# One stage in place of two: attention over chosen queries, its addition, normalisation and gate, three batches in flight

## The chip, the cores and the metric

The kernel is one program on one core of a Trainium2 chip. The metric is device time in microseconds (us), lower is better. A core has five engines that run side by side: TensorE (PE, matmuls and transposes through the PE array), VectorE (DVE), ScalarE (ACT), GpSimd (POOL) and SyncE (SP, here only an issuer of DMAs). They meet through semaphores. Each engine runs its own list of instructions in order, so an instruction that waits holds up all that stands behind it on that engine.

## The reference, cut to what matters

The whole model is two layers of attention and mixture of experts over x of 8 batches x 1024 rows x 256 columns. The change lies in the second half of the first attention and in the normalisation and router of the first mixture. Each of 16 heads attends with its 34 top-scoring queries only; all other rows of the head get the mean of V.

```python
Q_reduce = jnp.take_along_axis(Q, top_idx[..., None], axis=2)          # 34 queries a head
attn_scores = jnp.einsum('bhud,bhsd->bhus', Q_reduce, K) / scale
attn_probs = jax.nn.softmax(attn_scores, axis=-1)
context = jnp.einsum('bhus,bhsd->bhud', attn_probs, V)
V_mean = V.mean(axis=2, keepdims=True)
out = jnp.broadcast_to(V_mean, (batch, H, seq_len, HD))
out = out.at[b_idx, h_idx, top_idx].set(context)
attn = out.transpose(0, 2, 1, 3).reshape(batch, seq_len, d_model) @ Wo + bo
x = x + attn
xn = _layernorm(x)
probs = jax.nn.softmax(jnp.einsum('gsd,de->gse', xn, gate), axis=-1)   # 8 experts
```

## The kernel before

`two_layers` calls the stages one after the other: `constants`, `project_and_score`, `pick_queries`, `attend_selected`, `add_attention_and_gate`, `shared_ffn_and_choice`, `expert_ffn`, and then the second layer. Each stage is a block with its own program for each engine; a stage begins when all engines have left the one before. Nothing of one stage runs beside another.

`attend_selected` (L608, "stage d") runs over 8 batches in hardware loops. For a batch, PE projects K (four pieces of 512 columns, product L42) and V (four pieces) from the normalised x that lies in DRAM as two float16 parts. ACT writes K twice, as float32 and float16 (L773), POOL subtracts the two to get the low part (L874), and DVE writes V with its bias (L813). PE sums V over its rows with 8 float32 matmuls against ones (L719), ACT scales the sum (L777) and SP stores it to every row of `attn_rows` (L668). POOL gathers the chosen queries with six indirect DMAs (L869), DVE spreads them over the heads of a block with six multiplications by a mask (L820), PE turns them (L727). Then come six chunks of up to 102 rows (3 heads x 34 queries): scores S (L42, `scores(b, n)`), maximum and its negative on DVE (L798, L800), exponential on ACT (L760), eight transposes T (L741) copied out half by ACT (L789) and half by DVE (L834), the product with V, C (L751), and on DVE the division, mask and sum over heads (L837, L841, L848). POOL puts each chunk in `attn_rows` with an indirect DMA (L879). A batch starts when PE is through with the batch before.

`add_attention_and_gate` (L888, "stage e") runs over the same 8 batches. SP loads a batch of `attn_rows` and of x (L933, L934); POOL adds the bias `bo` to x (L958, eight additions). PE turns the attention rows, A (L987, 16 transposes; ACT copies, L1031), and multiplies by Wo, W (L1004, 32 instructions). DVE adds (L1070), takes statistics (L1074, L1077, L1079), ACT the square root (L1046), DVE sharpens the reciprocal (`sharpen_rstd`, L85) and normalises, N (L1091, eight instructions). PE turns the result, X (L987; ACT copies, L1039) and multiplies with the router's weights, G (L1017, 32 instructions). ACT writes the float16 part (L1043), POOL the low part (L966), DVE and ACT do the softmax over 8 experts (L1083 to L1104), POOL adds `b2` to x (L971). The kernel overlaps two batches by hand: `in_steps` lets `one(b, u, v)` do the first half of batch b and the second half of batch b - 1.

The order of work on each engine is the order in which the functions are written; there is no planner. PSUM (the accumulators) is full in stage e, and in stage d one bank, `bdp`, serves the turned queries.

Of the kernel before, what the change touches and what calls it, by code (L numbers as in the profile page):

```python
# [4 lines left out]
F32 = mybir.dt.float32  # L5
# [13 lines left out]
B = 8  # L19
# [588 lines left out]
def attend_selected(nc, g):  # L608


    NCH = 6
    HH = H // 2
    CH = [(n // 3, 3 * (n % 3), min(3, HH - 3 * (n % 3))) for n in range(NCH)]
    RM = 3 * TOP
    with ExitStack() as ctx:
# [4 lines left out]

# [5 lines left out]
        vm = sb("d_vm", [P, D])  # L626
# [8 lines left out]
        cr = sb("d_cr", [RM, NCH, HD])  # L635
        sc = [ctx.enter_context(nc.psum_tensor(f"d_sc{i}", [P, 2, 512], F32)) for i in range(2)]
        pt = ctx.enter_context(nc.psum_tensor("d_pt", [P, 2, 4, P], F32))
        bdp = ctx.enter_context(nc.psum_tensor("d_bdp", [P, 3, P], F32))
        cx = ctx.enter_context(nc.psum_tensor("d_cx", [P, P], F32))
        w_in, ws_hi, ws_lo, k_lo, bd_lo = (g.sem("d_" + n) for n in ("w_in", "ws_hi", "ws_lo", "k_lo", "bd_lo"))  # L640
        x_in = [g.sem(f"d_x_in{u}") for u in range(2)]
        (pj_ok, kt_ok, v_ok, vm_ok, vm_out, qg_in, e_ok, bdp_ok, bd_ok, sc_ok, mx_ok, nmx_ok, exp_ok, pt_ok,
         pTa_ok, pTb_ok, cx_ok, rinv_ok, cm_ok, cr_ok, put) = (g.sem("d_" + n) for n in (
             "pj", "kt", "v", "vm", "vm_out", "qg", "e", "bdp", "bd", "sc", "mx", "nmx", "exp", "pt",
             "pTa", "pTb", "cx", "rinv", "cm", "cr", "put"))
        mask1, mask2, mask3 = g.sem("d_mask1"), g.sem("d_mask2"), g.sem("d_mask3")
        x_b = g.xs.rearrange("(v u) i p c t -> v u i p c t", u=2)
        sel_b = g.sel_rows.rearrange("(v u r) a -> v u r a", u=2, r=H * TOP)
        out_b = g.attn_rows.rearrange("(b c p h) e -> b p c (h e)", b=B, p=P, h=H)
        with nc.allow_non_contiguous_dma(reason="bias columns and row numbers"), nc.Block() as block:  # L650
            @block.sync
            def _(sp):
                sp.dma_start(wk[:], split_load_w(g.Wk)).then_inc(w_in, 16)
# [3 lines left out]

                def load(v, u):
                    for i in range(2):
                        sp.dma_start(xs[u][i][:], x_b[v, u, i]).then_inc(x_in[u], 16)  # L660
                    for n, (hf, h0, nh) in enumerate(CH):
                        r0 = (hf * HH + h0) * TOP
                        sp.dma_start(idx[u][0:nh * TOP, n:n + 1],
                                     sel_b[v, u, r0:r0 + nh * TOP, :]).then_inc(x_in[u], 16)
# [17 lines left out]
            def _(pe):  # L682
                def scores(b, n):
                    hf, rows = CH[n][0], CH[n][2] * TOP
                    pe.wait_ge(bd_lo, b * NCH + n + 1)
                    if n == 0:
                        pe.wait_ge(k_lo, b * 2 + 2)
# [2037 lines left out]
```

## Time and profile before

| | us |
|---|---|
| runs: median of 3 (lowest to highest) | 3843.06 (3839.45 to 3847.08) |
| the profiled execution | 3830.1 |
| its span in the trace | 3828.1 |
| stage d and e together, from the first DMA issue of d to that of the next stage | 625.3 |

| engine | busy us | share of the span |
|---|---|---|
| PE | 3173.0 | 83% |
| DVE | 1859.1 | 49% |
| ACT | 1409.3 | 37% |
| POOL | 1160.1 | 30% |

The profile is one execution. A line of a group names the source line, the engine, the operation and out<-in, then how many, then busy time, mean duration in ns, and how long the engine had been idle before them and what ended that. A duration of one instruction is not its pace: matmuls and DVE instructions overlap at their ends, so that 24 matmuls of 379 ns take 5.3 us. The pace is read from the distance between starts. The column of the granted clock is the TensorE clock that was granted, 1.00 for 2.4 GHz and 0.50 for 1.2 GHz.

### The profile page before, as it was taken

What the parts mean: (1) busy time and instruction counts of PE and PEld (TensorE: products, weight loads), DVE (VectorE), ACT (ScalarE), POOL (GpSimd) and SP (SyncE); (2) the same over time, 40 slices, a digit from 0 to 9 for tenths busy, and PEclk for the clock granted to TensorE, in tenths of its full rate; (3) what the DMA queues carried; (4) which work ended last, traced back from release to release, by engine and by line L of the source; (5) the groups of instructions that cost most, each with busy time, mean ns of one, the idle gap of its engine ahead of it and who ended that gap; (6) DMA issues with size and microseconds to landing.
All of it is one profiled execution on the core that took longest, in us unless ns stands there. A gap on an engine that the chain in (4) does not pass through costs nothing. (4 is left out here: it accounts for less than half of the span.)

```text
span 3828.1 us, 56049 instructions
## 1 busy us (share of the span) xinstructions
PE 3173.0 (83%) x17860; PEld 2066.8 (54%) x17861; DVE 1859.1 (49%) x4389; ACT 1409.3 (37%) x2229; POOL 1160.1 (30%) x1250
## 2 busy tenths in 40 slices
PE   4777776888677799979995888889449999999998
PEld 2323321666566466656673666566335666666665
DVE  5555667455344576636653555565552222222222
ACT  4555565333333443335543433333051122221121
POOL 5222110333355100015552100110004555555454
PEclk7655555999876899989997999999669999999999
DMA  7644451111155322224432111110205545555553
GB/s 182 123 91 85 81 82 30 46 50 52 62 178 176 111 67 67 67 84 107 107 74 49 34 34 40 48 44 23 82 10 136 155 124 137 155 131 143 160 140 98
DMA packets 297725, 350.93 MB, mean 92 GB/s; under 512 B 48442, under 2 KB 235900, under 8 KB 297596
## 3 DMA queue, kind: packets, MB, share of 16 engines
q1 hardware_dynamic: 208380, 263.91, 23.6%
q0 software_dynamic: 47616, 59.84, 9.4%
q10 hardware_dynamic: 41600, 25.50, 2.2%
q8 instruction: 76, 1.25, 0.1%
q14 instruction: 53, 0.43, 0.0%
HBM read 235.20 MB, written 118.07 MB: 92 GB/s over the span
## 5 line engine op out<-in xcount | busy, mean ns | idle before, releaser
L2539 PE MATMUL k_h<-k_w,k_xT 128*128 x1280 | 578.2, 595 | 0.7 <-DVE k_xT L2606 0.7
L2614 DVE TENSOR_TENSOR k_it<-k_h,k_sl 128x512 f32<-128x512 f32 x160 | 110.7, 692 | 627.5 <-ACT k_sl L2586 627.5
L520 DVE TENSOR_REDUCE m_all<-b_ring 128x4 f32<-128x1024 f32 x256 | 299.6, 1214 | 199.8 <-PE b_ring L374 199.8
L374 PE MATMUL b_ring<-b_ks,b_qs 48*128 48x256 f16 x2048 | 265.0, 392 | 142.4 <-ACT b_ring L465 126.2
L2626 POOL DMA_INDIRECT out_dram<-k_y,k_di x160 | 256.9, 1606 | 337.2 <-DMA out_dram<-k_y,k_di 169.6
L2539 PEld LDWEIGHTS k_h<-k_w,k_xT 128*128 128x128 f32 x1280 | 231.7, 191 | 231.9 <-issue 231.8
L2524 PE MATMUL k_yp<-k_wo,k_iT 128*128 x1280 | 303.4, 380 | 0.9 <-ACT k_iT L2578 0.9
L2586 ACT ACTIVATE k_sl<-k_h 128x512 f32<-128x512 f32 x160 | 95.5, 597 | 463.5 <-PE k_h L2539 463.5
L465 ACT ACTIVATE b_ring<-b_ring 128x1024 f32<-128x1024 f32 x256 | 252.5, 1009 | 31.3 <-PE b_ring L374 21.4
L374 PEld LDWEIGHTS b_ring<-b_ks,b_qs 48*128 48x128 f16 x2048 | 86.1, 114 | 317.0 <-ACT b_ring L465 230.2
L2524 PEld LDWEIGHTS k_yp<-k_wo,k_iT 128*128 128x128 f32 x1280 | 231.0, 190 | 26.2 <-issue 1.6
L1573 POOL DMA_INDIRECT g_tk<-tab,g_eidx x64 | 78.1, 1221 | 472.7 <-DVE g_b1u L1685 455.6
L42 PE MATMUL s_hp<-s_xs,s_w1s 128*128 128x512 f16 x768 | 189.9, 386 | 16.5 <-DVE s_w1s L1470 16.5
L2481 POOL DMA_INDIRECT k_xg<-xn,k_si x160 | 161.7, 1011 | 136.5 <-POOL k_si L2479 130.6
L2578 ACT COPY k_iT<-k_ip 128x512 f32<-128x512 f32 x160 | 93.6, 585 | 296.3 <-PE k_ip L2530 296.3
L42 PE MATMUL s_yp<-s_w2s,s_hs 128*128 128x256 f16 x1536 | 186.6, 273 | 0.0
L1831 POOL TENSOR_TENSOR h_qs<-h_qkT,h_qs 128x512 f16<-128x512 f32 x32 | 37.0, 1156 | 482.0 <-ACT h_qs L2017 481.5
L42 PE MATMUL g_hp<-g_xs,g_w1s 128*128 128x512 f16 x768 | 170.1, 382 | 6.5 <-DVE g_w2s L1698 6.5
L42 PEld LDWEIGHTS s_yp<-s_w2s,s_hs 128*128 128x128 f16 x1536 | 149.5, 98 | 40.6
L42 PE MATMUL g_yp<-g_w2s,g_hs 128*128 128x256 f16 x1536 | 170.3, 273 | 0.0
L1342 ACT ACTIVATE s_h<-s_hp,s_b 128x512 f32<-128x512 f32 x128 | 88.0, 687 | 216.8 <-PE s_hp L42 208.8
L1950 PE MATMUL h_z<-h_v,h_pT 128*128 128x256 f32 x576 | 147.5, 405 | 20.9 <-DVE h_pT L2193 19.5
(377 smaller groups left out, 6062.6 us busy)
## 6 DMA issues: line engine op xcount, KB each, us to landing
k_w<-in_L_ffn_w_dram SPq DMA_DIRECT2D x128, 512.0 KB
k_wo<-in_L_ffn_wo_dram SPq DMA_DIRECT2D x64, 512.0 KB
g_w<-in_L_ffn_W_dram SPq DMA_DIRECT2D x16, 1024.0 KB
b_qs<-q SPq DMA_DIRECT2D x48, 256.0 KB, 11.9
a_xt<-in_L_attn_x_dram SPq DMA_DIRECT2D x8, 1024.0 KB, 5.9
xs<-a_xs SPq DMA_DIRECT2D x16, 512.0 KB, 4.6
q<-a_q SPq DMA_DIRECT2D x16, 512.0 KB, 3.7
q_rows<-a_qrow SPq DMA_DIRECT2D x8, 1024.0 KB, 4.4
```

Of the source, the lines that this page charges most:

```text
L42: ins = pe.matmul(out, left[i], right[j], start=first and r == 0, stop=last_ and r == len(parts) - 1)
L374: last = pe.matmul(out[:, par, UH * pair:UH * pair + UH], qs[u][rows, l0 + pair, P * c:P * c + P], ks[u][rows, l0 + pair, k0:k0 + UH], sta ...
L465: act.activation(flat(src), flat(src), ACT.Relu).then_inc(relu_ok, 1)
L520: dve.tensor_reduce(g.m_all[:, c, h0:h0 + 4].rearrange("p (i a) -> p a i", a=2), ring[i % RING][:].rearrange("p a (i t) -> p a i t", i=2), ...
L1950: last = pe.matmul(z[:, 0:D], pT[:, c, :], v_[:, c, :], start=(c == 0), stop=(c == n))
L2481: pool.indirect_dma_start(out=xg[u][:], out_offset=None, in_=g.xn3, in_offset=bass.IndirectOffsetOnAxis(ap=si[u][:], axis=0)).then_inc(x_i ...
L2524: last = pe.matmul(yp[u % 2][:], iT[:, k, :], wo[:, place, k, :], start=(k == 0), stop=(k == MC - 1))
L2539: last = pe.matmul(h[u % 2][:, m, :], xT[u % 2][:, k, :], w01[:, place, m, k, :], start=(k == 0), stop=(k == DC - 1))
L2578: act.copy(iT[:].rearrange("p a b -> p (a b)"), ip[:].rearrange("p a b -> p (a b)")).then_inc(iT_ok, 1)
L2586: act.activation(sl[:], h[u % 2][:, 0, :], ACT.Silu).then_inc(sl_ok, 1)
L2614: dve.tensor_tensor(it[u % 2][:], h[u % 2][:, 1, :], sl[:], ALU.mult).then_inc(it_ok, 1)
L2626: pool.indirect_dma_start(out=g.out, in_=y[:], in_offset=None, compute_op=ALU.add, out_offset=bass.IndirectOffsetOnAxis(ap=di[:], axis=0), ...
```

## The change

The two functions become one, `attend_and_gate`. It works in ten periods p = 0 to 9. In period p, batch p is attended (K Y V M B S T C), batch p - 1 gets its addition and statistics (A W R), and batch p - 2 is normalised and gated (N X G H P). The order of these units is written out for PE, ACT and DVE, and by hand in SP's and POOL's loops; all is unrolled, with no hardware loop. Eight batches and two periods more.

The semaphores are cleared and all engines meet once more before the stage. The sum of V goes over the eight row blocks on DVE first (`vsum`), and PE then needs one matmul in place of eight. `bdp` and the four `pj` banks and `gt` go: the turned queries and the turned x share `pt` with the turned probabilities, and A, W and G share the single bank `tp`, which is why W1 waits for the addition of W0, A2 for that of W1, and so on. PE waits for all of Wo, gate, bo and b2 (`wo_in`) before its first matmul; SP issues them behind both loads of x. ACT no longer issues DMAs; SP issues all of them in one order. A batch's attention is loaded back when its scatters have landed (`put`).

```diff
+    LAG = {**{k: 0 for k in "KYVMBSTC"}, **{k: 1 for k in "AWR"}, **{k: 2 for k in "NXGPH"}}
+    def units(order):
+        return [(kind, p - LAG[kind], int(n)) for p in range(B + 2) for kind, n in order.split() if 0 <= p - LAG[kind] < B]
+    PE_ORDER = units("K0 K1 K2 K3 V0 X0 V1 X1 V2 X2 V3 X3 M0 G0 B0 S0 A0 S1 A1 T0 S2 W0 C0 T1 S3 W1 C1 T2 A2 S4 C2 T3 A3 S5 C3 "
+                     "T4 W2 C4 T5 W3 C5")
+    ACT_ORDER = units("K0 K1 K2 K3 X0 X1 X2 X3 M0 B0 A0 S0 A1 S1 T0 P0 S2 T1 H0 S3 T2 A2 S4 T3 A3 S5 T4 H1 T5 R0")
+    DVE_ORDER = units("N0 Y0 N1 N2 N3 V0 V1 V2 V3 G0 B0 S0 S1 T0 P1 S2 W0 C0 T1 S3 W1 C1 T2 S4 C2 T3 S5 C3 T4 W2 C4 T5 W3 R0 C5")
...
+                load(0)
+                load(1)
+                load_x(0)
+                load_x(1)
+                sp.dma_start(wo[:], split_load_w(g.Wo)).then_inc(wo_in, 16)
...
+                for p in range(B + 2):
+                    e, f = p - 1, p - 2
+                    if 0 <= e < B:
+                        sp.wait_ge(put, 16 * NCH * (e + 1))
...
+                        sp.dma_start(a_[e % 2][:], attn[e]).then_inc(a_in[e % 2], 16)
...
+                for p in range(B + 2):
+                    e, f = p - 1, p - 2
+                    if p < B:
+                        key_low(p)
+                    if 0 <= e < B:
+                        add_bo(e)
+                    if f >= 0:
+                        add_b2(f)
+                    if p + 1 < B:
+                        gather(p + 1)
+                    if p < B:
+                        scatter(p, range(3))
+                    if f >= 0:
+                        x_low(f)
+                    if p < B:
+                        scatter(p, range(3, NCH))
...
+                def mean(b):
+                    pe.wait_ge(vs_ok, b + 1)
+                    pe.matmul(sc[0][:, 0, 0:D], g.ones[:], vsum[:], start=True, stop=True).then_inc(m_pj, 1)
...
+                def turn_normed(f, n):
+                    if n == 0:
+                        pe.wait_ge(xn_ok, f + 1)
...
+                pe.wait_ge(ws_lo, 2)
+                pe.wait_ge(wo_in, 64)
+                for kind, b, n in PE_ORDER:
...
+                    if n == 3:
+                        dve.wait_ge(v_ok, 4 * b + 4)
+                        dve.tensor_reduce(vsum[:], v_[:].rearrange("p c d -> p d c"), AX.X, ALU.add).then_inc(vs_ok, 1)
...
-        attend_selected(nc, g)
-        add_attention_and_gate(nc, g)
+
+        nc.clear_and_free_semaphores(sems)
+        sems.clear()
+        nc.all_engine_barrier()
+        g.passed = sem("passed0")
+        attend_and_gate(nc, g)
```

In the new DVE units, `masked` is Y (six multiplications, L820 before), `normed(f, q)` is N (N0 sharpens the reciprocal and does two of the eight normalisations, N1 to N3 do two each; only the last of N3 raises `xn_ok`). The other units do what the lines named above did.

## Rows read from the trace of the kernel before

**Rows 1.** The page's second section: the clock granted to TensorE, in 40 slices

```profile
PEclk7655555999876899989997999999669999999999
```

**Rows 2.** Views of d_vm and e_std: one instruction for each batch, with first and last start

```profile
L777 ACT ACTIVATE d_vm<-d_sc x8: 383/383/384, 678.0 to 995.1; 128x256 f32<-128x256 f32 x8
...
L1046 ACT ACTIVATE e_std<-e_var x8: 208/208/209, 1064.4 to 1252.9; 128x8 f32<-128x8 f32 x8
```

**Rows 3.** Windows: stretch, length, busy PE, PEld, DVE, ACT, POOL, clock, DMA, GB/s

```profile
835.00:880.00 45.00, 38.16 (x280) 29.78 (x279) 23.81 (x53) 17.07 (x34) 17.24 (x14) 1.00 0.16 48
...
1100.00:1150.00 50.00, 38.18 (x184) 32.80 (x184) 22.07 (x73) 18.06 (x26) 25.73 (x30) 0.70 0.53 184
```

**Rows 4.** Timeline, start and length in us: the ends of the two stages and a cleared barrier

```profile
649.73 0.39 SPq L653 DMA_DIRECT2D d_wk<-in_L_attn_Wk_dram  x1
...
660.38 7.77 PE L42 MATMUL d_sc<-d_xs,d_wks 128*128 128x512 f16 x24 [34.26 <-DMA d_idx<-sel_rows]
...
1040.87 3.13 SPq L934 DMA_DIRECT2D e_xin<-in_L_attn_x_dram  x1
...
1275.02 0.38 SPq L1207 DMA_DIRECT2D s_w<-in_L_ffn_Ws_dram  x1
...
2059.72 1.55 POOL L1585 DMA_INDIRECT x<-g_y,g_eidx  x1 [0.31 <-issue]
2068.37 0.38 SPq L1811 DMA_DIRECT2D h_w_rows<-in_L_attn_Wq_dram  x1
```

**Rows 5.** Timeline of PE through one batch of stage d

```profile
817.61 2.79 PE L42 MATMUL d_sc<-d_ks,d_bd 128*102 128x512 f16 x12
...
823.89 1.91 PE L751 MATMUL d_cx<-d_v,d_pT 128*102 128x128 f32 x16
825.64 0.87 PE L741 MATMUL d_pt<-ident,d_pm 102*128 102x102 f32 x8
...
843.33 5.34 PE L42 MATMUL d_sc<-d_xs,d_wks 128*128 128x512 f16 x24
848.51 5.40 PE L42 MATMUL d_sc<-d_wvs,d_xs 128*128 128x256 f16 x48
```

**Rows 6.** Stage e on PE at full clock: windows and one line of the timeline

```profile
1160.00:1164.00 4.00, 4.00 (x19) 3.47 (x19) 1.38 (x2) 0.00 (x0) 1.44 (x3) 0.97 0.00 0
...
1164.74 1.04 PE L987 MATMUL e_tp<-ident,e_xn 128*128 128x128 f32 x8
...
1169.00:1170.00 1.00, 1.00 (x12) 1.00 (x11) 0.34 (x4) 0.98 (x2) 0.06 (x1) 1.00 1.07 382
```

**Rows 7.** Timeline of DVE: 2048 elements a partition; eight normalisations with POOL idle

```profile
1282.59 2.29 DVE L1470 SCALAR_TENSOR_TENSOR s_w1s<-s_w,s_w1s 128x2048 f16<-128x2048 f32 x1 [12.34 <-ACT s_w1s L1330]
...
1147.74 2.67 DVE L1091 TENSOR_SCALAR e_xn<-e_x,e_mv,e_rstd 128x256 f32<-128x256 f32 x8
```

**Rows 8.** Timeline: DVE instructions without (first) and beside POOL's subtractions

```profile
674.04 1.28 DVE L820 TENSOR_TENSOR d_e<-d_qg,d_mask 102x128 f32<-102x128 f32 x6
...
810.20 4.22 POOL L874 TENSOR_TENSOR d_ks<-d_kT,d_ks 128x1024 f16<-128x1024 f32 x2
...
811.67 3.91 DVE L820 TENSOR_TENSOR d_e<-d_qg,d_mask 102x128 f32<-102x128 f32 x6 [1.67 <-DMA d_qg<-q_rows,d_idx]
...
2108.38 5.04 POOL L1831 TENSOR_TENSOR h_ks<-h_qkT,h_ks 128x512 f16<-128x512 f32 x4
...
2109.59 5.59 DVE L2081 TENSOR_SCALAR h_xn<-h_x,h_mv,h_rstd 128x256 f32<-128x256 f32 x8
```

**Rows 9.** Windows around a boundary of two batches in stage d

```profile
720.00:725.00 5.00, 1.93 (x10) 1.16 (x9) 2.93 (x9) 1.06 (x6) 1.20 (x1) 0.83 0.58 194
725.00:730.00 5.00, 4.91 (x12) 2.09 (x10) 2.00 (x6) 1.50 (x5) 0.00 (x0) 0.50 0.05 16
```

**Rows 10.** DMA issues: size, median us from issue to landing

```profile
e_attn<-attn_rows SPq DMA_DIRECT2D x8, 1024.0 KB, 5.7
...
attn_rows<-d_cr,d_idx POOLq DMA_INDIRECT x48, 2.3
```

More of the change, by code:

```diff
@@ L625, in attend_selected @@
         kT, v_ = sb("d_kT", [P, DC, S]), sb("d_v", [P, ST, D])
-        vm = sb("d_vm", [P, D])
+        vsum, vm = sb("d_vsum", [P, D]), sb("d_vm", [P, D])
         qg = sb("d_qg", [RM, NCH, HD])
@@ L639, in attend_selected @@
         cx = ctx.enter_context(nc.psum_tensor("d_cx", [P, P], F32))
[L640 to L645, printed above, removed]
+        pj = tp[:].rearrange("p a b -> p (a b)").rearrange("p (c d) -> p c d", c=2)
@@ new lines, in add_bo, with add_b2 @@
+                def add_bo(e):
+                    pool.wait_ge(xr_in[e % 2], 16 * (e // 2) + 16)
+                    for c in range(ST):
+                        last = pool.tensor_tensor(x_[e % 2][:, c, :], x_[e % 2][:, c, :], bo_row[:], ALU.add)
+                    last.then_inc(xb_ok, 1)
+                def add_b2(f):
+                    pool.wait_ge(xn_ok, f + 1)
+                    for c in range(ST):
+                        last = pool.tensor_tensor(x1[f % 2][:, c, :], x1[f % 2][:, c, :], b2_row[:], ALU.add)
+                    last.then_inc(xb2_ok, 1)
@@ new lines, in context @@
+                def context(b, n):
+                    hf, rows = CH[n][0], ROWS[n]
+                    pe.wait_ge(pTa_ok, NCH * b + n + 1)
+                    pe.wait_ge(pTb_ok, NCH * b + n + 1)
+                    if NCH * b + n:
+                        pe.wait_ge(cm_ok, NCH * b + n)
+                    for c in range(ST):
+                        last = pe.matmul(cx[0:rows, :], pT[:, c, 0:rows], v_[:, c, P * hf:P * hf + P],
+                                         start=(c == 0), stop=(c == ST - 1))
+                    last.then_inc(cx_ok, 1)
@@ new lines, in project @@
+                def project(e, n):
+                    if n % 2 == 0:
+                        pe.wait_ge(at_ok, 4 * e + n + 2)
+                    else:
+                        pe.wait_ge(x1_ok, 4 * e + n)
+                    for a in range(2):
+                        c = 2 * n + a
+                        for k in range(DC):
+                            last = pe.matmul(pj[:, a, :], aT[:, k, P * c:P * c + P], wo[:, k, :], start=(k == 0), stop=(k == DC - 1))
+                    last.then_inc(pj_ok, 1)
@@ new lines, in _ @@
+                for kind, b, n in ACT_ORDER:
+                    if kind == "K":
+                        keys(b, n)
+                    elif kind == "M":
+                        mean(b)
+                    elif kind == "B":
+                        queries(b)
+                    elif kind == "S":
+                        scores(b, n)
+                    elif kind == "T":
+                        turn(b, n)
+                    elif kind == "A":
+                        turn_attn(b, n)
+                    elif kind == "R":
+                        root(b)
+                    elif kind == "X":
+                        turn_normed(b, n)
+                    elif kind == "H":
+                        normed_high(b, n)
+                    elif kind == "P" and n == 0:
+                        gate_exp(b)
```

788 lines of the change are left out of this document (382 added, 406 removed).

## The prediction

> **What bounds the kernel now.** I read the granted clock by slices first [rows 1], then the pace of each stage [rows 2], then who is busy in each [rows 3], and last the timelines. Stage d starts a batch every (995.1 - 678.0) / 7 = 45.3 us, stage e every (1252.9 - 1064.4) / 7 = 26.9 us. In d PE is busy 38.2 of 45 us at full clock and everyone else half the time or less; in e PE is busy 38.2 of 50 us, but at a clock of 0.70. So a batch costs 72.2 us in two places that never overlap, and both are chains through PE with holes in them. From the first DMA issue of d to the first of the stage behind e it is 1275.0 - 649.7 = 625.3 us [rows 4]. Only this stretch changes; what stands before and behind has the same instructions.
>
> **What PE has to do for one batch, at full clock.** From starts, not durations: K 5.2 (843.33 to 848.51), V 5.3; a pair of scores 2.8, so S 1.3 a chunk and 7.8 in all; C 1.75 (823.89 to 825.64), 10.6 in all; T about 0.7, 4.2 in all [rows 5]. The transposes of queries, B, are six of the kind that go eight to 0.9: 0.8 with their issue. For W, 19 instructions in 4.0 us give 0.21 each, 32 make 6.8; A and X are 16 transposes each, eight in 1.04 less overlap, 1.9 and 1.9; G is 10.5 a us between the two windows that I weigh, 32 make 3.1 [rows 6]. The eight matmuls of the sum took about 3.7 us; the one that stays is two instructions, 0.5. Sum: 5.2 + 5.3 + 0.5 + 0.8 + 7.8 + 4.2 + 10.6 + 1.9 + 6.8 + 1.9 + 3.1 = 48.1 us. This is the floor of a full period, 24 us under 72.2. The windows scaled to a batch give DVE 23.8 + 22.1 x 26.9 / 50 = 35.7 us, ACT 26.9 and POOL 31.1 [rows 3], so none is the bound by its sum; what they can do is make PE wait.
>
> **From S0 to the end of C5.** Before, this took 843.33 - 817.61 = 25.7 us, of which some 3.1 are holes (PE work 22.6) [rows 5]. A and W add 1.9 + 6.8 = 8.7 us. They fill the hole before T0 and those of the last two chunks, 2.4 us together, and add none: W1 waits for an addition of 0.7 us on DVE but S3 and C0 lie between. So 25.7 + 8.7 - 2.4 = 32.0 us. POOL's part of it is hidden: six scatters follow their chunks.
>
> **The head of a period, without X and G (p = 0 and 1).** K and V 10.5; then DVE's last write of V 0.7 and the new sum over row blocks. No row shows that reduction; a pass over 2048 elements took 2.3 us [rows 7], and a reduction over 1024 took 1.2, so 2.3, with bounds 2.2 and 3. PE stands still for these 3.1 us. Then 0.5, B 0.8, and the two copies of the turned queries 1.1: 16.0 us. Before, the head was 45.3 - 25.7 = 19.6. So p = 0 takes 16.0 + 25.7 = 41.7, and p = 1 16.0 + 32.0 = 48.0.
>
> **The head of a full period (p = 2 to 7), where the case is decided.** X0 stands second behind V0 and waits for `xn_ok`, which N3 raises. Count from the start of K0. DVE has behind it W3 and statistics, R0 (var ready at 1.5), C5 to 2.4, then N0 with the sharpening to 3.9. Then Y, 1.3, then N1 to N3, 6 x 0.33 = 2.0 [rows 7, 8]. If nothing disturbs them `xn_ok` comes at 7.2, X0 would have been due at 6.5, and the hole is 0.7 us. The head is then 7.2 + X and V1 to V3 5.8 + 3.1 - 0.2 + 0.5 + G 3.1 + B and copies 1.7 = 21.2, the period 53.2.
>
> But POOL's additions fall just here: K's low part starts when K1 is written, 4.5, and runs to 6.6; its second half from 7.1 to 9.2; then add_bo, eight in a row, to 14.9. The trace shows what that does: while POOL ran its two subtractions, six Y took 3.91 us instead of 1.28, and eight normalisations took 5.59 us beside POOL against 2.67 without [rows 7, 8]. Y therefore is half caught by the first (4.5 to 6.6), squeezes its rest into the gap, and the six N wait to 9.2 and then go about 0.63 each between POOL's additions: 9.2 + 3.8 = 13.0. X0 waits 6.5 us, the head is 27.0, the period 59.0.
>
> The Trainium skill, page "SBUF — State Buffer", section "Who interferes with whom", says that the port pair that VectorE and GpSimd share is held for one whole instruction and that the loser blocks. By that rule a normalisation gets in after each addition of POOL, which is the 13.0 above. The trace agrees for h_xn, but not for Y: the six ended at 815.6, 1.2 us after POOL's second instruction, so that nearly all of them had let both go by, the boundary at 812.3 too [rows 8]. If N too waited until POOL's whole run is over, X0 would be at 14.9 + 2.0 = 16.9 and the period 63.
>
> Clock: in d, after a stretch of 5 us with 1.9 us of PE work, the clock fell to 0.50 for nearly 7 us [rows 9]; 6.5 us of standstill at X0 will do the same, and 6.8 us at 0.50 lose 3.4 us of work. Part of it lies beside the wait for the sum of V. I take 1.5, bounds 0 and 3.4. The period is 60.5; its ends are 53.2 and 63 + 3.4, say 66.5. Six make 363 us.
>
> **The start.** Before, PE began 660.4 - 649.7 = 10.7 us after the first issue, on the row numbers of batch 0 [rows 4]. Now it also waits for `wo_in`, issued behind load(1), both x and Wo: two issues for x cost 1.2 us if the queue is free and 6.9 if it is full as at 1040.87 [rows 4], four more 2.0, landing some 5. That is 8 to 14 us later; I take 11. The barrier with cleared semaphores: after the last scatter (2061.3, landing 3.9) the next stage began 3.2 us later [rows 4]; an ordinary end takes about 1, so 2 us more. Start 10.7 + 11 + 2 = 24.
>
> **The tail (p = 8 and 9).** Nothing is left to hide chains. The last scatter is issued 3.8 us after C5, lands in 2.3, the load of it lands 5.7 later [rows 10], 12.0 with its issue; N, X and G of batch 6 take until 16, so it is covered. A and W through one bank, each piece waiting for a copy of 0.6 or an addition of 0.7, at low clock: 18.5, to 34.5; statistics and root 2.0; sharpening 0.9 and N 2.7: 40. X 4.5, G 4.8, softmax 0.8, then the two float16 copies 2.0, which ACT did beside G before and which now stand behind the exponential, the low part 4.2, the store 3.9, the boundary 1: 61 us, bounds 52 and 65.
>
> **Sum.** 24 + 41.7 + 48.0 + 363 + 61 = 537.7, and 2.4 for a clock dip in p = 1: 540 us against 625.3. That is 85 us less. The profiled execution took 3830.1 and would become 3745; the median of the runs lies 13 above it, so I take 3843 - 85 = 3758 us. The two overlapped stages save 24 us a batch on PE's floor; 12 of these go into waits inside the period.
>
> **The edits with one answer.** ACT's two DMA issues for a batch go to SP: 0.4 us each on an engine with nothing to compute, though SP's order now matters. SP waits first for `put` and then issues the load of the next batch and x, both needed a period later. `mean`'s store stands behind x1's store, and this behind POOL's add_b2, 20 us into the period; the scatters want it at about 38. A0 wants the attention at 28, and it is there at 12. If that cover went, A0 would wait and S1 and all behind it with it. Table loads of ACT (1.28 us) fall in its waits.
>
> **The rivals.**
>
> DVE slips through (25%): N is hardly held because POOL starts K's low part later or the turns fall well. For: the gap between POOL's two halves, where Y's rest fits. Against: of the eight batches' Y seven took 3.8 to 4.0 us like the one shown, and only the first, with POOL idle, 1.28 [rows 8]. Period 53.2, no dip, tail 55: 24 + 41.7 + 48 + 319 + 55 = 488, 137 less, 3706.
>
> The longer lock (13%): N waits for the whole run of add_bo, each period has a full dip. Period 66.5, tail 64: 24 + 42 + 52 + 399 + 64 = 581, 44 less, 3799.
>
> The overlap doesn't come (7%): the waits through the single bank `tp` (A2 behind W1's addition, W behind copies) put e's chain end to end with d's. Against: between each pair lie S, T and C units of 1.3 to 1.8 us. Period 42 + 27 = 69, then 24 + 42 + 55 + 414 + 62 = 597, 28 less, 3815.
>
> Slower than before (6%): the clock. Every us of PE work at 1.2 GHz costs one more us. If each full period had the clock of stage e, 0.70 [rows 3], its 48 us become 69, and with 11 us of waits 80: 24 + 44 + 62 + 480 + 66 = 676, 51 more, 3894. It decides from a period of 74.7, which is 14 us more than mine: when a third of PE's work goes at half clock. For: e, with 5 us holes, had it at 0.70 in spite of busy PE. Against: d, whose batches have a boundary like the one of 5 us with little work too, had 0.9 in the slices that lie wholly in it [rows 1], and a period has one long hole in 60 us.
>
> **How the numbers follow.** My forecast has 47%, and 2% lie elsewhere. The range takes in the first three rivals in most of their width: 3690 to 3812. A difference under 0.2%, 8 us, can't be told from none. Faster 0.91, same 0.03, slower 0.06.
>
> **What the profile after would show.** Starts of d_vm 60 us apart (rival 53, 66, 69, 80). The longest wait of PE in a period is X0 for DVE's xn, about 6 us, and the second the matmul of the sum behind the reduction, 3 us. Y and N beside POOL's additions mean more than 0.5 us each. The clock falls once a period. The first matmul comes 24 us after the first issue, on a weight or bias DMA. I am wrong if another wait is longer than these, above all at A0 (the put and load chain), at S0 (K's low part or B), or if the clock falls twice.

## The result and the profile after

The changed kernel took 3806.32 us (median of 4 runs, 3799.33 to 3809.43) against 3845.07 (4 runs, 3839.45 to 3847.44) of the kernel before on the same chip: ratio 0.9899, interval 0.988 to 0.9917. It is faster by 38.8 us, less than half of the 85 that I forecast. The profiled execution of after took 3807.9 us, its span is 3806.1; that of before took 3830.1, so between the two profiles only 22.2 us lie. The kernel before took 3830.1 and 3832.0 us in its two profiled executions but 3840 to 3845 in the medians of its other runs, and no profile shows one of those; the changed kernel has no such difference. So where the table below gives back 33.9 us outside the stage, the medians give back only 56.1 - 38.8 = 17.3.

The first reading is a table by stage, each length taken from the starts of the first DMA issue or the first matmul of a stage. It has to sum to the difference of the spans.

| stretch, us | before | after | difference |
|---|---|---|---|
| up to the first issue of the changed stage | 649.7 | 653.0 | +3.3 |
| d and e, or the merged stage | 625.3 | 569.2 | -56.1 |
| shared and expert networks of the first mixture | 793.4 | 790.4 | -3.0 |
| second layer up to its mixture | 801.0 | 804.4 | +3.4 |
| second mixture, first to last start of `k_h` | 941.4 | 971.8 | +30.4 |
| the end | 17.3 | 17.3 | 0 |

So two things went another way than forecast: the stage gained 56 and not 85, and a stage whose source nobody touched took back up to 30 between these two executions. The second row of `k_h` is line for line the same code as the first (views of the tile, before and after; the two numbers behind the durations are first and last start):

```profile
L2539 PE MATMUL k_h<-k_w,k_xT x1280: 592/592/1214, 2869.4 to 3810.8; 128*128 x183
```

```profile
L2632 PE MATMUL k_h<-k_w,k_xT x1280: 592/592/1215, 2817.0 to 3788.8; 128*128 x183
```

Now inside the merged stage. The clock by slices, which answers [rows 1], and d_vm, which answers [rows 2] (page and tile view of after):

```profile
PEclk8565555898986999989997999998579999999999
...
L983 ACT ACTIVATE d_vm<-d_sc x8: 384/384/386, 695.3 to 1111.1; 128x256 f32<-128x256 f32 x8
```

Batches come every (1111.1 - 695.3) / 7 = 59.4 us in the mean of short and full periods, where d and e together had 72.2. The timeline of PE at the start of the stage and through the head of one full period:

```profile
676.64 2.72 PE L42 MATMUL d_sc<-d_xs,d_wks 128*128 128x512 f16 x6 [47.93 <-DMA e_b_row<-in_L_ffn_bs_dram]
...
837.72 5.34 PE L42 MATMUL d_sc<-d_xs,d_wks 128*128 128x512 f16 x24
842.90 1.47 PE L42 MATMUL d_sc<-d_wvs,d_xs 128*128 128x256 f16 x12
846.84 0.66 PE L896 MATMUL d_pt<-ident,e_xn 128*128 128x128 f32 x4 [2.46 <-DVE e_xn L1147]
...
852.14 0.60 PE L896 MATMUL d_pt<-ident,e_xn 128*128 128x128 f32 x4
856.77 1.22 PE L840 MATMUL d_sc<-d_vsum,ones 128*128 128x256 f32 x2 [4.03 <-DVE d_vsum L1077]
857.78 6.83 PE L936 MATMUL e_tp<-e_gate,e_xnT 128*128 128x8 f32 x32
864.47 1.15 PE L852 MATMUL d_pt<-ident,d_e 102*128 102x102 f32 x6
866.00 2.80 PE L42 MATMUL d_sc<-d_ks,d_bd 128*102 128x512 f16 x6 [0.38 <-DVE d_bd L1083]
```

The number in brackets is the time PE stood before the group, and what ended it. PE stands twice, 2.5 us at X0 and 4.0 us at the matmul of the sum, and G behind it takes 6.83 us where I had counted 3.1. The windows over the same period say why (length; busy PE, PEld, DVE, ACT, POOL; clock; DMA share; GB/s):

```profile
844.00:855.00 11.00, 6.27 (x56) 5.34 (x53) 7.40 (x15) 2.72 (x5) 10.65 (x12) 1.00 1.01 325
855.00:869.00 14.00, 11.85 (x48) 10.13 (x49) 3.38 (x10) 1.28 (x5) 11.33 (x13) 0.52 0.64 193
869.00:900.00 31.00, 29.54 (x221) 25.71 (x220) 20.31 (x48) 16.32 (x27) 8.58 (x6) 0.99 0.05 10
```

For 14 us the granted clock is at its lower level, 1.2 GHz, and PE is busy in 11.9 of them: 11.85 x 0.48 = 5.7 us of work lost in this stretch. Each of the six full periods has one like it, and three of them (p = 2, 4 and 6) a second, shorter one ahead of it, 3.4 us right behind the hole of X0 (784.0 to 787.4 in p = 2). These three take 64.2 us and the others 62.3 to 62.4. 773.54 to 1152.9 is 379.4 us, 63.2 a period. DVE and POOL in the same head:

```profile
841.63 3.22 DVE L1063 TENSOR_TENSOR d_e<-d_qg,d_mask 102x128 f32<-102x128 f32 x6
844.78 2.01 DVE L1147 TENSOR_SCALAR e_xn<-e_x,e_mv,e_rstd 128x256 f32<-128x256 f32 x6
...
L1077 DVE TENSOR_REDUCE d_vsum<-d_v x8: 3593/3651/3659, 690.4 to 1106.1; 128x256 f32<-128x2048 f32 x8
```

```profile
841.87 2.23 POOL L757 TENSOR_TENSOR d_ks<-d_kT,d_ks 128x1024 f16<-128x1024 f32 x1 [0.57 <-ACT d_ks L976]
844.45 4.33 POOL L757 TENSOR_TENSOR d_ks<-d_kT,d_ks 128x1024 f16<-128x1024 f32 x1 [0.35 <-ACT d_ks L976]
```

The tail, from the end of the last C5 (1152.9) to the next stage (1222.2), is 69.3 us. Two lines of it:

```profile
1155.88 5.94 DVE L1147 TENSOR_SCALAR e_xn<-e_x,e_mv,e_rstd 128x256 f32<-128x256 f32 x8
1156.55 5.85 POOL L770 TENSOR_TENSOR e_xin<-e_xin,e_bo_row 128x256 f32<-128x256 f32 x8
```

### The profile page after: what moved, and what is told of

Read it like the earlier page. It is cut to its first block and busy times, and to the rows that moved or that the text cites. A ratio compares the mean times of both kernels' runs of the same rounds, so it can differ in the third digit from the quotient of the medians.

```text
span 3806.1 us, 54936 instructions
## 1 busy us (share of the span) xinstructions
PE 3158.9 (83%) x17748; PEld 2060.1 (54%) x17749; DVE 1877.4 (49%) x4397; ACT 1398.1 (37%) x2204; POOL 1174.5 (31%) x1250
## 5 line engine op out<-in xcount | busy, mean ns | idle before, releaser
L2617 PE MATMUL k_yp<-k_wo,k_iT 128*128 x1280 | 311.3, 387 | 0.9 <-ACT k_iT L2671 0.9
```

The lines of the kernel that those rows point to most:

```text
L2617: last = pe.matmul(yp[u % 2][:], iT[:, k, :], wo[:, place, k, :], start=(k == 0), stop=(k == MC - 1))
```

## The experiments

Diffs are against the changed kernel, or against the kernel before where the name begins with `before` or ends with `unrolled`, or with `pad` in it. "Stage" is the merged stage (569.2 in after, 625.3 for d and e in before). I compare stages rather than spans, since what stands ahead of the change was 20 us shorter in four of the twenty profiled executions, whichever kernel ran. A stage's length comes from one execution of each kernel. A low stretch is one in which the granted clock is at 1.2 GHz.

**gate_first.** G covers DVE's reduction.

```diff
-    PE_ORDER = units("... V3 X3 M0 G0 B0 S0 ...
+    PE_ORDER = units("... V3 X3 G0 M0 B0 S0 ...
```

> The changed kernel with G0 ahead of M0 in PE's order, so that the router's product stands in the hole in which PE waits for the sum of V. In the changed kernel's trace the wait is 4.03 us, the clock falls in it to 0.50 and stays there for 12 us, and G takes 6.8 us in place of 3.1. Theory (the hole behind the sum of V costs twice, by its length and by the clock): the wait shrinks to about 1 us, the clock stays at 1.00, a full period goes from 63.2 to about 56.5 us, the kernel loses 6 x 6.7 = 40 us. Rival A (the clock falls for the wait of X0 before it, and would fall anyway): only the length goes, 3 us a period, 18 us. Rival B (another chain ends the period, as POOL's or the scatters): less than 6 us in all.

Measured: 3765.1 us, ratio to before 0.9796 (0.9748 to 0.9843); stage 538.0, 31.2 less than after; a full period is 57.9 us, 5.4 less. My theory asked for 6.7 and rival A for 3. The same place on PE, and the window of its slow clock:

```profile
843.27 0.66 PE L896 MATMUL d_pt<-ident,e_xn 128*128 128x128 f32 x4 [2.47 <-DVE e_xn L1147]
...
849.84 4.89 PE L936 MATMUL e_tp<-e_gate,e_xnT 128*128 128x8 f32 x32 [0.67 <-ACT e_xnT L1019]
854.59 1.20 PE L840 MATMUL d_sc<-d_vsum,ones 128*128 128x256 f32 x2
```

```profile
852.00:863.00 11.00, 10.62 (x42) 7.75 (x42) 4.12 (x12) 3.49 (x8) 9.61 (x12) 0.53 0.67 214
```

The hole of 4.0 us before the sum matmul is gone, a new one of 0.7 stands before G, which waits for X's last copy, G lost 1.9 us, and the long low stretch is 10 us (four periods) or 7 us (two) in place of 14. So the hole cost more than its length: in a full period PE stands 3.6 us less, and the low clock costs 1.9 us less.

**y_last.** DVE normalises first and spreads the queries behind it.

```diff
-    DVE_ORDER = units("N0 Y0 N1 N2 N3 V0 ...
+    DVE_ORDER = units("N0 N1 N2 N3 Y0 V0 ...
```

> The changed kernel with Y0 behind N3 in DVE's order, so that X0 waits for eight normalisations only and not for the six multiplications too. In the changed kernel's trace X0 waits 2.46 us and the six Y take 3.2 us beside POOL's first subtraction. Theory (Y beside POOL's subtraction is what X0 waits for): X0's wait goes to 0, 2.5 us a period earlier, 15 us in all, if Y is over before DVE has to write V; Y then meets POOL's second subtraction and some additions and V0 on DVE comes 2 us late, which costs PE nothing since V's banks are not reused before M0. Rival (the sum of V ends the head anyway: DVE's last write of V moves to the same place): the wait before M0 grows by what X0's wait lost, and the kernel changes by less than 5 us.

Measured: 3808.71 us, 0.9907 (0.9874 to 0.9939); stage 576.1, 6.9 longer. The gain did not come, since what waits for POOL moved with the order:

```profile
838.91 7.51 DVE L1147 TENSOR_SCALAR e_xn<-e_x,e_mv,e_rstd 128x256 f32<-128x256 f32 x8
840.12 2.16 POOL L757 TENSOR_TENSOR d_ks<-d_kT,d_ks 128x1024 f16<-128x1024 f32 x1 [0.56 <-ACT d_ks L976]
```

Here the eight normalisations took 7.5 us beside POOL's two subtractions, and X0's wait grew from 2.5 to 3.9 us. In after the six came through in 2.0 and POOL's second subtraction took 4.33 instead of 2.1. In both kernels POOL arrives in the middle of a run of DVE: at 840.12 in y_last and at 841.87 in after it got in behind one instruction, at 844.45 in after it stood through six normalisations. What decides between the two stays open. Neither the theory nor the rival has X0's wait grow; the hole before the sum stayed at 4.0 us, and the second, shorter low stretch now comes in all six full periods.

**late_wo.** The wait for Wo, gate, bo and b2 stands where they are used.

```diff
                 pe.wait_ge(ws_lo, 2)
-                pe.wait_ge(wo_in, 64)
...
                 def project(e, n):
+                    if e == 0 and n == 0:
+                        pe.wait_ge(wo_in, 64)
```

The same is done on POOL, at its first bias addition.

> The changed kernel with the wait for Wo, the router's weights and both bias rows taken from PE's start and from POOL's, and put in front of the first W and the first addition of bo. PE then starts on the row numbers of batch 0. Theory: the first matmul comes at 663.5 in place of 676.6 (the first issue is at 653.0, and 10.7 us was the distance before), 13 us earlier, all of it on the path: 13 us less. Rival (the later DMAs fill the queue and the gathers of batch 0 land later, or the second load is what batch 1 waits for): less than 6 us less.

Measured: 3775.94 us, 0.9846 (0.9796 to 0.9896); stage 559.5, 9.7 less. PE began 11.0 us after the first issue instead of 23.6:

```profile
642.20 3.15 PE L42 MATMUL d_sc<-d_xs,d_wks 128*128 128x512 f16 x7 [35.70 <-DMA d_idx<-sel_rows]
```

The term of 11 us for `wo_in` is borne out, with 12.6; the 2 us for the barrier are not seen (below). The 9.7 us of the stage lie between my 13 and the rival's 6: PE began 12.6 us sooner, but p = 0 grew from 46.7 to 50.3 us.

**before_again.** The kernel before, once more, for the second mixture.

> The kernel before, once more, for its trace alone. In the two traces so far the second mixture at the end, which the change does not touch, took 940.9 us from its first to its last matmul in the kernel before and 971.4 in the changed one, which eats 30 of the 56 us that the merged stage saved. Theory A (the time of that mixture varies from execution to execution by some 15 us either way with the landing of its DMAs, and the trace of before was a lucky one): this trace shows another value, 950 to 960. Theory B (the change makes it slower, by addresses or by code that lies elsewhere): this trace shows 941 within 5 us, and every variant of the changed kernel shows 965 or more.

Measured: second mixture 941.8 us (941.4 before), stage 621.8. So the 941 in the trace of before was not a single lucky execution. But theory B, in its words 965 or more in every variant, missed too: the variants of the changed kernel took 952 to 972 us. And the other runs of the kernel before are some 10 us longer in the median than these two profiled ones, so 941 need not be its usual value.

**sum_in_steps.** Three additions as the blocks of V come and a last small one, in place of the reduction.

```diff
-                        dve.tensor_reduce(vsum[:], v_[:].rearrange("p c d -> p d c"), AX.X, ALU.add).then_inc(vs_ok, 1)
+                        first = v_[:, 0:2, :] if n == 1 else vt[:]
+                        dve.tensor_tensor(vt[:], first, v_[:, 2 * n:2 * n + 2, :], ALU.add).then_inc(vt_ok, 1)
+                    if n == 3:
+                        dve.wait_ge(vt_ok, 3 * b + 3)
+                        dve.tensor_tensor(vsum[:], vt[:, 0, :], vt[:, 1, :], ALU.add).then_inc(vs_ok, 1)
```

> The sum of V over its row blocks is taken in steps as the blocks come (three additions of 512 columns a partition, one of 256) instead of one reduction behind the last; everything else as in the changed kernel. The reduction took 3.65 us and made a hole of 4.0 us before the matmul of the sum; behind V3 there would now stand one addition of 512 columns and one of 256, some 1.0 us, so a hole near 1.5. Theory 'length': the hole costs only its length: 2.5 us a batch, 8 x 2.5 = 20, stage 549, time 3786. Theory 'length and clock': G and the sum matmul no longer stand in a stretch that falls to half clock so early; 2 us a full period on top, stage 537, time 3774. Rival: DVE, which now works between the V's, delays what follows; the hole stays over 3 us and the time at 3806.

Measured: 3776.3 us, 0.9848 (0.9807 to 0.989); stage 554.7, 14.5 less. In the full periods the hole is 2.4 to 2.5 us instead of 4.0, so 1.6 a batch, 12.8 for eight: the gain is hardly more than that length. G still took 6.83 us, and the low stretches are as long as in after, 92 us in the six full periods. Here a shorter hole behind which the clock still fell gave back its length and nothing else; gate_first, which filled it, gave more.

**x_after_v.** As sum_in_steps, and X stands behind V3.

```diff
-    "... V0 X0 V1 X1 V2 X2 V3 X3 M0 G0 ...
+    "... V0 V1 V2 V3 X0 X1 X2 X3 M0 G0 ...
```

> As sum_in_steps, and PE turns the normalised rows (X) behind V3 and not between the V's, so that X0 is due 5.3 us later than the normalisation was ready (2.5 us late before) and its four transposes cover DVE's last additions for the sum. No hole over 1 us should be left between K0 and S0. Theory 'the holes make the clock fall': with both gone the clock stays at 1.00 through the period, and a full period takes 48.1 + what S to C lose in small waits, 51 to 53 us against 63: stage 569 - 8 x 4 - 6 x 6 = 500 (490 to 510), time 3737. Rival 'the clock falls anyway' (at the small holes or by the stretch of narrow matmuls of G and B): a stretch of some 10 us at 0.50 stays in each period, period 57, stage 532, time 3770.

Measured: 3766.28 us, 0.982 (0.9777 to 0.9862); stage 536.4, the rival's numbers (532, 3770) and not mine. The wait of X0 is gone, as meant, but my 500 was wrong: the four values on DVE now queue behind N, and the additions beside POOL took 1.2 to 1.3 us instead of 0.7, so the sum matmul waited 3.3 us. The clock fell right behind that hole, from 904 to 917, and G took 6.83 there (6.4 to 6.8 in the six). I had counted a hole as closed without following the queue of the engine that closes it.

**no_holes.** As x_after_v with `G0` ahead of `M0`.

> As x_after_v, where DVE's backlog still left 3.3 us before the matmul of the sum and the clock fell once a period; now PE also multiplies by the router's weights (G, 3.1 us at full clock) ahead of that matmul. Between K0 and S0 no hole over 1 us should be left. Theory 'holes make the clock fall': the granted clock stays at 1.00 through the period, G takes 3.1 to 3.3 us and not 6.8, a full period 51 to 53 us; stage 536.4 - 8 x 3 (hole) - 6 x 5 (clock) = 482 (475 to 495), time 3715. Rival 'the clock falls by the narrow matmuls of G and B': G still takes 5 to 7 us; stage 512, time 3745.

Measured: 3741.41 us, 0.9757 (0.9721 to 0.9792); stage 507.3, 61.9 less than after. By stage and time that is the rival (512, 3745) and not the theory (482, 3715). K0 of p = 2 stands at 764.40 and of p = 7 at 1035.13, so a full period is 54.1 us. One head of a period:

```profile
885.88 1.14 PE L898 MATMUL d_pt<-ident,e_xn 128*128 128x128 f32 x8 [0.24 <-ACT e_xnT L1021]
887.69 3.74 PE L938 MATMUL e_tp<-e_gate,e_xnT 128*128 128x8 f32 x32 [0.68 <-ACT e_xnT L1021]
891.29 0.68 PE L842 MATMUL d_sc<-d_vsum,ones 128*128 128x256 f32 x2
```

No hole over 0.7 us is left in this head, and the clock is at 0.50 for some 4 us in this period (891 to 895), 7 us in four others (943 to 950 in the next) and 10 in p = 2 (779 to 789), where after had 14 and more. Over the full periods (windows of after, then of no_holes, whose six periods go from 764.4 to 1089.1):

```profile
773.50:1152.70 379.20, 330.07 (x2136) 271.06 (x2135) 223.17 (x553) 150.79 (x270) 201.41 (x185) 0.88 0.37 114
```

```profile
774.00:1087.00 313.00, 297.25 (x2058) 243.14 (x2056) 215.94 (x535) 144.04 (x261) 202.96 (x182) 0.93 0.43 134
```

PE stands still for 16 us where it was 49. The holes brought the larger part: a full period is 54.1 us, near the theory's 51 to 53, and G takes 3.7 to 5.8 us in place of 6.8. But a dip is left in every full period without any long hole, at G and B, so the rival is right for a part. What brings the rest of the dip stays open.

**no_holes_late_wo.** Both edits.

> As no_holes, and the wait for Wo, gate, bo and b2 stands at the first W on PE and the first bias addition on POOL (as in late_wo, where PE began 12.6 us earlier and the stage was 9.7 us shorter). The two edits touch different places, so they should add: 10 to 12 us less than no_holes. Rival: they overlap (the start is hidden by something that now bounds p = 0 and 1), less than 5 us.

Measured: 3728.64 us, 0.9699 (0.9649 to 0.975); stage 501.9, 5.4 less than no_holes: near the rival. PE began 11.0 us sooner, but p = 0 became 7.1 us longer, by a wait at the sum matmul of batch 0:

```profile
675.98 1.30 DVE L1067 TENSOR_TENSOR d_e<-d_qg,d_mask 102x128 f32<-102x128 f32 x6 [13.63 <-DMA d_qg<-q_rows,d_idx]
```

```profile
682.37 1.22 PE L843 MATMUL d_sc<-d_vsum,ones 128*128 128x256 f32 x2 [6.72 <-DVE d_vsum L1087]
```

DVE's Y0 stands ahead of V0 and waits for the gathered queries; DVE had done nothing for 13.6 us, with V0 ready behind it. A start that is earlier on one engine meets the next latest input.

**before_unrolled**: the kernel before with the hardware loops of d and e written out (`with pe.Fori(0, B // 2) as v:` becomes `for v in range(B // 2):`, and so on each engine). **before_cleared**: the kernel before with only the cleared semaphores and the meeting of the engines ahead of d.

> The kernel before with the hardware loops of stages d and e written out (same instructions, same order, no overlap of the two). Two questions. First, what do loops cost there: with none the stretch of 625 becomes 610 to 620 (a turn's end costs below 1 us an engine), or stays. Second, the second mixture, which nobody touched and which took 941 us before and 957 to 972 in the changed kernels, where it sits in loops far behind: theory 'place of code' (so many more instructions ahead of it move its loops) expects 957 or more here; theory 'semaphores' or 'queues' expects 941.

> The kernel before with only the clearing of the semaphores and the meeting of all engines ahead of stage d. It costs 2 us there by my sum. Theory 'semaphores' for the second mixture: other semaphore numbers and one clear more make it 957 or more; theories 'place of code' and 'queues' expect 941.

Measured: before_unrolled 3846.51 us, 1.0008 (0.9986 to 1.0031); stage 624.2, so the loops cost nothing that shows there; second mixture 959.1, 17 more than in the profile of before. The ten runs bear out only a part of that: their median is 4 us above that of the kernel before, and the interval ends at 12. before_cleared: stage 624.8, against 625.3 and 621.8, so the clearing costs less than two executions differ; second mixture 942.8. So, in profiled executions, it goes with the code written out ahead and not with the semaphores. **pool_unrolled** and **others_unrolled** split the engines, then **pe_unrolled**, **act_unrolled** and **dve_unrolled**.

> The kernel before with the hardware loop of stage d written out on POOL alone. Writing out the loops of all engines left the stretch of 625 us as it was (624.2) and made the untouched second mixture 959.1 us in place of 941 to 943. Theory 'it is POOL's code' (the second mixture hangs on POOL's gathers and scatters): 955 or more here, and 943 in others_unrolled. Rival 'another engine's code': 943 here and 955 or more there. Both near 950: several engines add up.

> The kernel before with the hardware loops of stages d and e written out on PE, ACT, DVE and SP, and POOL's left. The other half of the question of pool_unrolled: 943 us in the second mixture if it is POOL's code, 955 or more if it is another engine's.

> The kernel before with the hardware loops of stages d and e written out on PE alone. Written out on PE, ACT, DVE and SP together they made the untouched second mixture 967.7 us in place of 941 to 943, on POOL alone 945.6. Theory 'PE's code' (PE has the most instructions, and the second mixture waits on PE's chain): 957 or more here, 941 to 946 in act_unrolled and dve_unrolled. Rival 'all add up': each of the three between 945 and 955.

> As pe_unrolled, on ACT alone. Theory 'PE's code': second mixture 941 to 946 us. Rivals: 957 or more if it is ACT's code, 945 to 955 if all add up.

> As pe_unrolled, on DVE alone. Theory 'PE's code': second mixture 941 to 946 us. Rivals: 957 or more if it is DVE's code, 945 to 955 if all add up.

| written out | second mixture, us | late tiles |
|---|---|---|
| nothing (before, before_again) | 941.4, 941.8 | 12, 12 |
| POOL | 945.6 | 14 |
| DVE | 944.4 | 12 |
| ACT | 950.9 | 11 |
| PE | 965.5 | 21 |
| PE, ACT, DVE, SP | 967.7 | 26 |
| all | 959.1 | 23 |
| after | 971.8 | 28 |

POOL, my theory, fell: 945.6 and 967.7 the other way round. It is mostly PE's code, though ACT's 950.9 lies above the 941 to 946 that I expected; each value is of one execution. A tile of the second mixture takes PE 5.82 us, and all but a few do so in every kernel; "late" is one that took over 5.9, counted from the starts of `k_ip` of the 160 tiles. Kernels with PE's code written out have 21 or more of them, all others 16 or fewer. What ends the waits of late tiles is a gather (views of the waits, before and then pe_unrolled):

```profile
PE k_xp L2517 <- DMA k_xg<-xn,k_si: 16.9, 11, 8.8
```

```profile
PE k_xp L2517 <- DMA k_xg<-xn,k_si: 34.4, 18, 8.7
```

The gathers themselves land later: from issue to landing they take 3.2 to 3.4 us in the median over the second mixture where PE's loops stand, and 3.4 to 3.6 in the kernels with PE's code written out, the merged ones among them. The loading of code beside them is no likely cause: in the whole second mixture the instruction queues moved 2 packets in pe_unrolled and 3 at most in before and after.

**pe_pad_40** and **pe_pad_2500**: the kernel before with 40, or 2500, waits on PE at the end of e for a semaphore that is there.

```diff
+                for _ in range(40):
+                    pe.wait_ge(w_in, 64)
```

> The kernel before with 40 waits more on PE at the end of stage e, all for a semaphore that is long there (no work, some 40 instructions more in PE's program). Writing out PE's loops, some thousands of instructions more ahead of the second mixture, made that 965.5 us in place of 941 to 943. Theory 'it is where PE's code lies' (a shift of its loops against some boundary): a small shift can do it, so the second mixture may move by 5 us or more here too. Theory 'it is how much PE's code there is': 941 to 943 here, 955 or more in pe_pad_2500. Rival 'it is neither, but the timing with which the written-out stages leave PE and the DMA queues': 941 to 943 in both.

> As pe_pad_40 with 2500 waits. Stage e ends later by what they take on PE, 30 to 130 us, which is no matter here. 'How much code': second mixture 955 us or more. 'Where': anything between 941 and 970. 'Neither': 941 to 943.

Measured: second mixture 949.2 with 40 waits and 942.9 with 2500 (stage 624.5 and 754.8). So it isn't the mere amount of PE's instructions: 2500 moved it by 1 us. The 8 us with 40 of them lie mostly in three tiles of over 8 us, as do the 9 of act_unrolled, where before has one such tile; that can be the place of the code or the luck of one execution. How PE's code delays a gather that POOL issues stays open.

**five_edits**: no_holes_late_wo, with ACT's two copies ahead of the exponential in p = 8 and 9, and the last bias addition of POOL one period earlier.

```diff
+    ACT_ORDER += units("X0 X1 X2 X3 H0 H1 A0 A1 P0 A2 A3 R0", range(B, B + 2))
...
+                    if p == B - 1:
+                        add_bo(p)
```

> As no_holes_late_wo (stage 501.9, time 3729), with two edits to the tail, the last two periods: ACT writes the two float16 copies ahead of the softmax's exponential and not behind it, and POOL adds bo to the last batch of x one period earlier, so that it doesn't run beside DVE's normalisation. In the tail that normalisation took 5.9 us beside POOL (2.7 undisturbed), and the copies stood 2.0 us in the last chain. Theory: 3.2 + 2.0 = 5 us less, stage 497, time 3724. Rival: the bias addition of the last batch, now in the middle of period 7 beside DVE's maxima, holds up the chain of scores there and costs what the tail gains: stage 502. The second mixture is expected anywhere between 945 and 972, since PE's code is as long as in the changed kernel.

Measured: 3724.8 us, 0.9698 (0.9671 to 0.9724); stage 491.3, 10.6 less than no_holes_late_wo, twice what I expected. The normalisation, beside nothing now:

```profile
1090.40 2.88 DVE L1160 TENSOR_SCALAR e_xn<-e_x,e_mv,e_rstd 128x256 f32<-128x256 f32 x8
```

It took 2.9 instead of 5.9, and G behind it 4.53 instead of 6.99; the copies stand in G's time, off the last chain. It has the lowest median of all, though only 4 us under no_holes_late_wo, and the runs of the two overlap. Against before, the stage fell from 625.3 to 491.3 us, and the second mixture, 960.6, took 19 of that back between the profiles.

## Why the forecast was wrong

**By its own steps, in the profile of after.**

| step | forecast | measured | by |
|---|---|---|---|
| start | 24 | 23.6 | -0.4 |
| p0 | 41.7 | 46.7 | +5.0 |
| p1, with a dip | 50.4 | 50.2 | -0.2 |
| six full periods | 363 | 379.4 | +16.4 |
| tail | 61 | 69.3 | +8.3 |
| stage | 540 | 569.2 | +29 |
| the rest of the kernel | 0 | +33.9 | +33.9 |

The rest of the kernel: 22.2 gained between the profiles, where the stage gave 56.1. Of the 33.9 the second mixture has 30.4. By the medians the rest is 17.3 and not 33.9, and where the difference lies no profile shows.

The measured 3806 us and 569 of the stage lie nearest to the rival of the longer lock (3799, 581), but that is chance: normalisation never waited for the whole run of additions.

**What held.** The floor and the overlap. The clock record and PE's busy time divide a full period (from K0 of p = 2 to the end of p = 7, by six) into PE standing still, what the low clock costs (half of the time in which PE is busy at 1.2 GHz), and the rest, which is PE's work at full clock (forecast: 59.0 without the clock, less 48.1, is 10.9 of standstill):

| us a full period | length | PE stands | cost of the low clock | rest |
|---|---|---|---|---|
| forecast | 60.5 | 10.9 | 1.5 | 48.1 |
| after | 63.3 | 8.2 | 7.1 | 48.0 |
| y_last | 65.0 | 9.7 | 7.3 | 48.0 |
| sum_in_steps | 61.5 | 6.1 | 7.4 | 48.0 |
| x_after_v | 59.0 | 5.3 | 5.6 | 48.1 |
| gate_first | 57.9 | 4.6 | 5.2 | 48.2 |
| no_holes | 54.1 | 2.6 | 3.2 | 48.3 |

So the sum of PE's work was right in every kernel. The first matmul at 24. That X0 would wait for DVE's normalisation and that the matmul of the sum would wait too, though the order of the two was wrong: the longer is that of the sum, 4.0 against 2.5. That nothing at A0 or S0 was late. That the clock falls once a period held in three full periods; in the other three it fell twice, which the prediction had named as a sign of being wrong. The rival of the overlap that doesn't come is out, and so is the one slower than before.

**The wait at X0, 6.5 us forecast, 2.5 measured.** I let POOL win every time the two meet. The six Y beside the first subtraction took 3.22 us, not the 3.9 of [rows 8] and more; the six N then ran at their free pace, 2.01 (0.33 each, where I had asked for over 0.5), and it was POOL that stood, 4.33 for a subtraction of 2.1. POOL's instruction began at 844.45 and cannot have run before 846.7 if it needs its 2.1: it stood through all six. y_last shows N at 7.5 beside the same instructions of POOL, in another order. The add_bo run, which my 13.0 rested on, began only after N was through. The rule of the Trainium skill, page "SBUF — State Buffer", section "Who interferes with whom", gives the ports to the one that issues first, for one whole instruction. By that rule POOL would have come in behind one normalisation of 0.33 us; the row disagrees, as that of Y did in my prediction. The same trace agrees at 841.87, where POOL did come in behind one multiplication. So neither the rule nor its contrary could be counted on here. By this alone the forecast erred to the high side, by 4.0 us a period; the 25% of "DVE slips through" were nearer than my forecast on this step.

**The clock, 1.5 us a period forecast with 3.4 as its bound, 7.1 measured.** This is the step that failed most: 5.6 us in each of six periods, 34 us. That the stage missed by 29 only is luck, since the wait at X0 erred the other way by 24. I took [rows 9], one stretch of 5 us with little work and 7 us at 0.50 behind it, as the price of one hole. Here two holes of 2.5 and 4.0 us lie 6 to 7.5 us apart, and the low stretch was 14 us long with PE busy in it, with 3.4 us more in half of the periods, so the bound from [rows 9] was no bound. The runs show the link: 4 us less hole, 7 to 10 us low (gate_first); no hole over 0.7 in the head, 3 to 10 us low (no_holes). Not all of G's 6.83 us is the clock's: its 32 matmuls took 3.6 us at full clock (887.69 to 891.29 in no_holes), where I had 3.1.

**The reduction, 2.3 us with bounds of 2.2 and 3, measured 3.65.** It lies outside its bounds, with POOL idle too (3.59 at 690.4). I priced it by a pass that reads 2048 elements in their order [rows 7]; this one reads every 256th. The three additions and the small one do the same sum in 3 x 0.69 + 0.46 = 2.5 us. I did not run a reduction over contiguous elements, so that it is the stride is argued, not shown. The hole was 4.0 to 4.5 us instead of 3.1.

**T0, nothing forecast, 1.0 to 1.5 us measured.** I had the hole before T0 as filled and ACT's table loads as hidden in its waits. Here one is not: ACT copies A0, loads a table from 870.19 to 871.48, while the maximum is ready at 870.25, and only then computes the exponential for which T0 waits 1.46 us.

The full period, from the table: 60.5 - 2.7 (10.9 to 8.2 of standstill) + 5.6 (the clock) = 63.4, 0.1 from the measured one.

**p0, +5.0.** PE came from a standstill, and K took 7.8 instead of 5.2 and S 3.8 instead of 2.8 at the low clock, the reduction 1.3 more. I had priced the first period at full clock without a row for it, though [rows 4] had the same K at 7.77.

**The tail, +8.3.** I noted that POOL's addition holds the normalisation for the full periods and left it out where it did hold it: 5.94 instead of 2.7. The clock then was low, with G at 7.0 in the last period where I had 4.8. These are 5.4 of the 8.3 us. five_edits took both away, moved ACT's copies too, and 10.6 us went with them.

**"Only this stretch changes."** This sentence failed. Same source is not same place in the program: over nine kernels with the merged stage the second mixture took 952.2 to 971.8 us, in the mean 963.2, against 941.4 to 949.2 in the five executions in which no loop was written out. That is some 20 us in the profiles, and 17.3 for the whole rest by the medians, a fifth of the 85, and no row of the stage could have shown it. The cause is open beyond its tie to PE's code.

## What to carry to other kernels

Price a hole on PE by its length plus what the clock loses behind it, and fill it with work that is ready before making it shorter: exchanging two units of PE's order took 31 us off the stage, where the whole change had taken 56. Before calling a hole closed, follow the queue of the engine that closes it, since an instruction waiting ahead (Y0 for a gather, N for POOL) hides ready work behind it. Compare stages that were not touched too: their difference belongs to the price of the change.

## What the runs showed of the hardware that I had not expected

A reduction of 2048 float32 elements a partition, read with a stride of 256, took 3.65 us, against 2.29 for a pass in order; four additions of the same data took 2.5. The pass is another instruction, so that the stride is the cause is not shown.

DVE and POOL on the same pair of operands do not have a fixed loser: POOL's subtraction took 2.1 us alone and 4.33 beside six normalisations, and eight normalisations took 2.7 alone, 5.9 beside additions and 7.5 beside two subtractions and two additions. Which engine gets in first at a meeting followed no rule that these rows show.

PE's clock fell in heads of a period whose longest hole was 0.7 us, for 3 to 10 us, in or right behind the 32 matmuls of 8 columns of G (no_holes).

Writing out PE's loops in an early stage, with the same instructions run, went with a late stage 24 us longer (965.5 against 941.4, one and two profiled executions), though 2500 idle instructions did not (942.9); hardware loops themselves cost nothing that shows (624.2 against 625.3 us).
